# Mixture-of-experts stage: rows ahead of weights in the load queue, and six buffers for the bias columns

## The diff under test

The bias columns of unit u go to buffer u % 6 instead of u % 3, and the wait before their load asks for the biased result of unit u - 6 instead of u - 3. The loop of SyncE issues the rows of a unit, with their two waits, ahead of its weights and columns instead of behind them. The waits of the rows (unit u - 3 turned in and noted) and of the weights (second matrix of unit u - 3 split) are as they were.

```diff
     RING = 3
+    COLUMN_RING = 6
...
-        self.col = [sbuf(ctx, nc, f"e_col{r}", [P, FC + 1]) for r in range(self.RING)]
+        self.col = [sbuf(ctx, nc, f"e_col{r}", [P, FC + 1]) for r in range(self.COLUMN_RING)]
...
         free("columns")
-        sp.dma_start(self.col[r][:], columns[one].rearrange("a p c -> (a p) c")).then_inc(self.loaded[r].sem, 16)
+        sp.dma_start(self.col[u % self.COLUMN_RING][:], columns[one].rearrange("a p c -> (a p) c")).then_inc(self.loaded[r].sem, 16)
...
                     if what == "weights":
                         sp.wait_ge(w_low.sem, w2_by(u - 3))
                     else:
-                        hold(sp, yb, u - 2)
+                        hold(sp, yb, u - weights.COLUMN_RING + 1)
                 return wait
 
             for u in range(3, N):
-                weights.load(sp, u, free(u))
                 sp.wait_ge(x_turned.sem, u - 2)
                 sp.wait_ge(noted.sem, 3 * (u - 2))
                 weights.load_rows(sp, k.sorted_rows, u)
+                weights.load(sp, u, free(u))
...
-                                   bias=col[u % 3][:, CB1 + f:CB1 + f + 1]).then_inc(hg.sem, 1)
+                                   bias=col[u % weights.COLUMN_RING][:, CB1 + f:CB1 + f + 1]).then_inc(hg.sem, 1)
...
-                act.activation(yT[:, u % 2, :], bank[DOWN][:], ACT.Identity, bias=col[u % 3][:, CB2:CB2 + 1])\
+                act.activation(yT[:, u % 2, :], bank[DOWN][:], ACT.Identity, bias=col[u % weights.COLUMN_RING][:, CB2:CB2 + 1])\
```

## The program it belongs to

```python
logits = flat_x @ router_w + router_b                 # 4096 rows, 8 experts
topk_scores, topk_idx = jax.lax.top_k(logits, 2)
gates = jax.nn.softmax(topk_scores, axis=-1)
for e in range(8):
    h = jax.nn.gelu(flat_x @ w1[e] + b1[e], approximate=False)   # 128 -> 512
    y = h @ w2[e] + b2[e]                                        # 512 -> 128
    w_e = jnp.sum(jnp.where(topk_idx == e, gates, 0.0), axis=-1, keepdims=True)
    mixed = mixed + w_e * y
```

## The kernel as it stood

| what | value |
|---|---|
| median of 3 runs | 2513.53 us (2505.54 to 2522.32) |
| the profiled execution, its span | 2508.77 us, 2507.0 us |
| 2435 to 2455 us (20 us): busy PE, DVE, ACT, POOL | 14.27, 12.47, 11.53, 7.90 us |
| the same stretch: granted clock of TensorE, DMA share | 0.91, 0.34 |
| 2355 to 2375 us: granted clock, DMA share | 0.91, 0.39 |
| load of a unit's rows: issue to landing | 2.9 us |
| load of a weight matrix: issue to landing | 3.7 us |
| four transposes on PE at full clock (L1997) | 0.60 us |

### One profiled run, no edit

The page is one execution under the profiler, slowest core; times in us unless marked ns, Lnnn a source line. Parts: engine busy times, 40 slices in busy tenths (PEclk is TensorE's granted clock), DMA queues, the critical chain, the costliest instruction groups (busy, mean ns, idle before and its releaser), DMA issues. The chain is left out here.

```text
span 2507.0 us, 41340 instructions
## 1 busy us (share of the span) xinstructions
PE 2203.4 (88%) x13914; PEld 1470.2 (59%) x13914; DVE 1641.0 (65%) x3995; ACT 1430.3 (57%) x2483; POOL 1531.9 (61%) x1548
## 2 busy tenths in 40 slices
PE   3676999999999999999999579999999999967774
PEld 2345666666666666666665246666666666645553
DVE  5876555555555555555554468888888888856564
ACT  2222454444444544444444568988988988965552
POOL 5762655655566556555666448887887888823333
PEclk8778999999999999999999779999999999988897
DMA  2002000000000000000000100000000000003334
GB/s 85 1 1 100 1 1 1 1 1 1 1 2 1 1 1 1 1 1 1 1 1 1 51 5 12 18 17 12 18 17 12 18 17 6 14 28 100 95 106 132
DMA packets 54461, 55.63 MB, mean 22 GB/s; under 512 B 9440, under 2 KB 39584, under 8 KB 54112
## 3 DMA queue, kind: packets, MB, share of 16 engines
q1 hardware_dynamic: 48192, 40.44, 5.7%
q0 software_dynamic: 4992, 10.30, 1.2%
q10 hardware_dynamic: 1056, 2.10, 0.3%
HBM read 34.22 MB, written 18.60 MB: 21 GB/s over the span
## 5 line engine op out<-in xcount | busy, mean ns | idle before, releaser
L862 ACT ACTIVATE probT<-score_t 128x512 f32<-128x512 f32 (+3 forms) x768 | 335.0, 488 | 584.5 <-PE score_t L749 580.3
L1015 POOL TENSOR_TENSOR prob_sum<-prob_sum,probT 128x1024 f32<-128x1024 f32 (+3 forms) x256 | 414.3, 1618 | 50.0 <-ACT probT L862 27.0
L911 DVE TENSOR_REDUCE neg_part<-work 128x2 f32<-128x1024 f32 (+3 forms) x256 | 250.5, 1021 | 195.3 <-PE work L729 193.2
L761 PE MATMUL av<-probT,v_sb 128*64 128x512 f32 (+3 forms) x1536 | 286.9, 494 | 0.0
L1007 POOL TENSOR_SCALAR_AFFINE_SELECT probT<-probT 128x256 f32<-128x256 f32 x256 | 118.9, 464 | 263.6 <-ACT probT L862 262.8
L1022 POOL TENSOR_TENSOR prob_sum<-probT 128x768 f32<-128x768 f32 x64 | 135.1, 2110 | 175.4 <-ACT probT L862 175.4
L1589 PE MATMUL l_bank<-l_h,l_w 128*128 128x512 f32 x512 | 230.5, 593 | 1.0 <-ACT l_x L1693 1.0
L1721 DVE TENSOR_SCALAR l_xhat<-l_bank,l_mv,l_rstd 128x128 f32<-128x128 f32 x512 | 172.9, 400 | 51.4 <-POOL l_rstd L1481 44.0
L911 DVE TENSOR_REDUCE neg_max<-work 128x2 f32<-128x256 f32 (+3 forms) x128 | 103.3, 826 | 137.1 <-PE work L729 137.1
L1638 ACT ACTIVATE l_h<-l_bank,l_col 128x512 f32<-128x512 f32 x256 | 175.2, 686 | 27.2 <-PE l_bank L1556 26.1
L1955 POOL DMA_INDIRECT parts<-e_y_rows,e_to_row x92 | 91.3, 992 | 160.2 <-ACT e_y_rows L2035 98.9
(11 more groups left out here) (295 smaller groups left out, 5866.8 us busy)
## 6 DMA issues: line engine op xcount, KB each, us to landing
e_w_raw<-in_e_w SPq DMA_DIRECT2D x46, 256.0 KB, 3.7
sorted_rows<-sink SPq DMA_DIRECT2D x1, 6072.0 KB, 18.3
e_rows<-sorted_rows SPq DMA_DIRECT2D x23, 264.0 KB, 2.9
l_w<-in_l_w SPq DMA_DIRECT2D x16, 256.0 KB, 2.8
resid<-in_x SPq DMA_DIRECT2D x4, 512.0 KB, 7.2
out<-resid SPq DMA_DIRECT2D x8, 256.0 KB, 2.3
w_raw<-in_wqkv SPq DMA_DIRECT2D x1, 1536.0 KB, 8.5
l_wqkv<-in_l_wqkv SPq DMA_DIRECT2D x8, 192.0 KB, 2.5
```

Source lines behind the costliest of these rows:

```text
L761: ins = pe.matmul(av[half(h), c0:CH], v_sb[:, t // 2 % 2, j, t % 2 * P + h * DH:t % 2 * P + h * DH + DH], probT[:, n % RING, h, c0:CH], st ...
L862: act.activation(probT[:, n % RING, h, c0:CH], st[:, (2 * n + h) % 3, c0:CH], ACT.Exp, scale=SCALE)\
L911: slots.release(dve.tensor_reduce(to.rearrange("p h a -> p (h a)"), work[:, slots.at("rows", n, r), :, 0:width], AX.X, ALU.max, negate=Tru ...
L1015: pool.tensor_tensor(to, to, slot, ALU.add).then_inc(summed.sem, 1)
```

## A guess before measuring

The prediction took a loop through the SP queue, with no engine full, to set the experts stage's period. Twenty units saving 20 x (10.1 - 7.6) = 50 us, the rest unchanged, gave 2463 us, range 2450 to 2482.

## On the chip

Change in run time: -3.4%.

The changed kernel took 2429.81 us (median of 4 runs, 2428.8 to 2433.22), beside 2516.25 us before (4 runs): ratio 0.9663, 95% interval 0.9628 to 0.9699.

The account below looks back on a forecast made before the run.

Parts of the forecast that it names:

- The cause: Experts stage, SP queue: columns wait for unit u - 3's biased result, rows queue behind them; PE idles 2.8 us a unit.
- The two waits must not be added: Experts stage: ACT's 31.2 us wait for columns and PE's 47.9 us for rows overlap; both should leave the path.
- The step that failed: Experts stage: twenty of 23 units are loaded inside it, saving 20 x (10.1 - 7.6) = 50 us.
- The period before: Experts stage, unit to unit in the old kernel: 10.1 us, beside readings of 10.2 late and 9.4 at the start.
- The period after: Experts stage, unit to unit in the changed kernel: 7.4 us from two derivations, taken as 7.6.
- The first: One slot on preloaded buffers, 2243.16 to 2249.92, 6.8 us, plus 0.6 us of transposes on PE: 7.4 us.
- the allowance: New period taken as 7.6 us instead of 7.4, since DVE and PE are both near 7 us of work a slot.
- The second way: Late experts stage: the old period less PE's waits for rows, 10.2 - 2.8 = 7.4 us.
- The way to the other side: GpSimd's scatters and 25% more transfers per microsecond crowd: period only 10 us, time about 2512 us; thought weak, no separate chance.

## Afterwards

### Why the prediction was wrong: the cause was right, the size was not

**The cause.** The stage works through units of 512 rows, one in each slot of its pipeline, and the period is the time from one unit to the next. The bias columns had three buffers, so those of unit u could only be ordered once the result of unit u - 3 was biased, at the end of a slot, and they were wanted at the start of the next. SyncE issues in order, so the next loads of rows stood behind them and came late as well. With six buffers the columns are issued some 3.4 us ahead of their use instead of 1.7 and the rows, in the new order, some 10 us ahead instead of 2.9. Both have landed when they are wanted, and the time from unit to unit falls from 10.51 to 6.47 us, which is 80.8 us in twenty units. With the six buffers alone, without the new order, the kernel took 2431.2 us, beside 2429.81 with both. The prediction named this loop, and it held. It had the loads earlier than they came, rows by about two slots and weights by more than one: rows came one and a half slots ahead of use, and weights 4.6 us ahead, two thirds of a slot, since their three buffers held the queue instead. That cost nothing here.

**The part of the order.** The forecast treated the two parts of the change as one. With rows ordered first but three column buffers the kernel took 2461.6 us, beside 2511.35 for the kernel before, measured with it: rows in time, columns still late. Once the columns have six buffers the order is worth nothing that can be measured, since the rows, issued behind the weights and columns, still go out 3.3 to 4.3 us ahead of use and land in 2.8 to 3.7.

**The two waits must not be added.** The forecast said so, since ScalarE's wait for columns and TensorE's for rows overlap, and this was right. With only the rows late (six column buffers, the rows held back until the result of unit u - 3 was biased) the kernel took 2502.1 us, and with only the columns late 2461.6 us. They cost 71 and 32 us over the kernel with neither, 103 in sum, but both together only 80 to 82: some 22 us are common to both.

**The step that failed.** The size of the gain, not its cause: the forecast let twenty units save 20 x (10.1 - 7.6) = 50 us; the traces show 20 x (10.51 - 6.47) = 80.8 us. Two terms were mis-sized.

- *The period before* was taken as 10.1 us, beside readings of 10.2 for the late units and 9.4 for one unit at the start. Between them, from 2267.94 to 2347.44 us, seven units took 11.4 us each, at granted clocks of 0.72 to 0.85. Over twenty units the mean is 10.51 us. This makes 8 us of the miss.
- *The period after* was taken as 7.6 us and is 6.47. This makes 23 us. It was built in two ways that seemed to confirm each other, and both were too long. The first took one slot on preloaded buffers, from ACT's split of the weights to the end of its bias (2243.16 to 2249.92, 6.8 us), and added 0.6 us of transposes and 0.2 us of allowance. In that slot ACT (ScalarE) waited 1.59 us for PE (TensorE's matmuls), so its interval is not the period; PE's twenty-four matmuls and four transposes there ran from 2242.93 to 2249.03, 6.1 us, and four transposes move the next matmul by only some 0.44 us (2304.57 to 2304.92, and a first step of 0.32 instead of 0.23), though they show 0.60 us of busy time. PE's own sum gives 6.5 us. The reason given for the allowance, that DVE (VectorE) and PE have near 7 us of work a slot, was too high as well: in the changed kernel it is 125.94 / 20 = 6.3 and 129.29 / 20 = 6.5. The second way took the late period less the wait for rows, 10.2 - 2.8 = 7.4. This keeps the slower matmuls of the late stage in the new period. The eight units that ran at the higher clock throughout took 9.55 us in the mean, and 9.55 - 2.8 would have given 6.7.

**The clock.** The subtraction left out what the wait did to the work behind it. With ten filler matmuls put into each wait of TensorE in the kernel before, the loads as late as ever, the granted clock in the stage was 1.00 instead of 0.89 and the kernel took 2490.83 us instead of 2511.35: the twenty units took 188.5 us instead of 210.25, so the lower clock cost 21.7 us. Put together, 56.5 us of waiting for rows and 21.7 us of clock are 78.2 of the 80.8 us. The other 2.6 us are not assigned.

The profile before already showed it: a granted clock of 0.91 was in the table, and behind twelve of the twenty waits for rows the matmuls stepped by 0.43 us instead of 0.23. The Trainium skill, page "TensorE: Matmul & The Clock Gate", section "HAM oscillation — how this bites in real kernels", says that a wait for a load between tiles can return TensorE to its slow clock, so that the next tile starts slow each time. This case's trace agrees in part: steps of 0.43 us followed waits for rows of 2.6 to 3.0 us and were gone where the waits were filled, but not each time. Eight of the twenty waits, as long as the others (2.3 to 3.1 us), were followed by the higher clock; here the measurement decides, and the slow start costs 21.7 us over twenty units.

**The way to the other side.** The strongest risk named was that GpSimd's scatters and 25% more transfers per microsecond crowd each other and keep the period near 10 us. The transfers grew by much more, from 98 to 156 GB/s at a DMA share of 0.52 instead of 0.35, and the loads of rows took 3.3 us to land instead of 2.9 (medians). With the loads ordered this early nothing waited for that, and PE stayed full.

### What to carry to other kernels

A small buffer with too few copies can hold a whole in-order load queue: look for the wait that stands ahead of other loads, not only for the load that lands last. Here three more copies of 2.5 KB were worth 80 us of 2511. When a periodic wait of TensorE goes away and TensorE is the engine with the most work, take the new period from the sum of its own steps at the higher clock, start to start, not from the old period less the wait; the work behind the wait may get faster too. Take the old period from the whole stage, first unit to last: here stretches of it differed by a fifth and single units by a third (9.35 to 12.33 us).

### What the runs showed of the hardware

More work can take less time: 210 matmuls of 0.23 us more made the kernel 20.5 us faster, with the loads as late as before: TensorE worked where it had idled, and its granted clock in the stage was 1.00 instead of 0.89.

The same wait need not have the same price. Waits of 2.87 and 2.85 us, one unit apart, were followed by granted clocks of 0.84 and 1.00 and by periods of 10.91 and 9.50 us.

At the higher clock the fp32r matmuls of 128x512 step by 0.23 us here (2246.23 to 2248.80, eleven steps, in the kernel before), and by 0.43 us at the lower. The Trainium skill, page "TensorE: Matmul & The Clock Gate", section "Wait — 56ns, not 53.3ns?", gives 215.7 and 426.7 ns for that width; the lower clock agrees, and at the higher one the measurement of this case is some 8% longer and decides.
